# Scatter stage of a graph kernel: eight summed tiles instead of nine, and gate arguments made by two engines

### What is the reference?

```python
cdiff = jnp.abs(curvature[row] - curvature[col])[:, None]
gate = jax.nn.sigmoid(cdiff * W_curv[:, 0] + b_curv)
msg = x[col] * gate
summed = jax.ops.segment_sum(msg, row, num_segments=N)
cnt = jax.ops.segment_sum(jnp.ones((msg.shape[0], 1), msg.dtype), row, num_segments=N)
...
sums = jax.ops.segment_sum(edge_attr, src, num_segments=n_nodes)
```

### What does the change do?

Eight tiles of a chunk are summed and 19 scattered. ScalarE computes curvature difference times weight, 27 activations of 64 columns a chunk, and VectorE adds the bias in 9 pieces after it has made the one-hots of the next chunk. Some VectorE instructions are split into shorter ones. The products of the last two summed tiles of a chunk are issued in the next chunk's step, between the look-up and the extras.

```diff
-SUMMED = 9
+SUMMED = 8
+LATE = 2
+SHORT = 3
+PAIR = 2
...
+                        act.wait_ge(diff_ready, i + 1)
+                        act.wait_ge(rows_made, i)
+                        for j in range(TC):
+                            ins = nc.scalar.activation(gate[:, j, :], w_curv[:], ACT.Copy, scale=diff[:, j:j + 1])
+                        ins.then_inc(weighed, 1)
                         act.wait_ge(arg_ready, i + 1)
                         nc.scalar.activation(gate[:], gate[:], ACT.Sigmoid).then_inc(gate_ready, 1)
...
-                        v.tensor_scalar(sum_hots[:, (k * SUMMED + i) % HOTS, :], col_id[:, 0:FULL * 512],
-                                        src_c[:, bass.ds(c * TC + (SENT + i), 1)], None,
-                                        ALU.is_equal).then_inc(sum_hot_made, 1)
+                        for n0, n in pieces(FULL * 512, FULL * 256):
+                            ins = v.tensor_scalar(sum_hots[:, (k * SUMMED + i) % HOTS, n0:n0 + n], col_id[:, n0:n0 + n],
+                                                  src_c[:, bass.ds(c * TC + (SENT + i), 1)], None, ALU.is_equal)
+                        ins.then_inc(sum_hot_made, 1)
...
+                        for t0, n in pieces(SUMMED, 2 * SHORT):      # rest_hot: was one instruction
+                        for t0, n in pieces(SUMMED, SHORT):          # hot_hi: was one instruction
...
-                        for t0, n in pieces(SUMMED, GR):             # leave_rest and low_part
+                        for t0, n in pieces(SUMMED, PAIR):
...
+                        for t0, n in pieces(TC, PIECE):              # hot_lo, picked, curv_src: were one instruction each
...
-                        for i in range(TC):
-                            ins = v.scalar_tensor_tensor(out=gate[:, i, :], in0=w_curv[:], scalar=diff[:, i:i + 1],
-                                                         in1=b_curv[:], op0=ALU.mult, op1=ALU.add)
+                        dve.sem_inc(diff_ready, 1)
+
+                    def add_bias(c):
+
+                        dve.wait_ge(weighed, c + 1)
+                        for t0, n in pieces(TC, GR):
+                            ins = v.tensor_tensor(gate[:, t0:t0 + n, :], gate[:, t0:t0 + n, :],
+                                                  bc(b_curv[:].unsqueeze(1), [P, n, D]), ALU.add)
                         ins.then_inc(arg_ready, 1)
...
                         if not last:
                             find(i + 1, 1 - k, link, first)
+                        add_bias(i)
                         before_hot(6)
...
-                        node_products(c, k, 12 + SENT * 3, SUMMED * 3 * FULL)
+                        node_products(c, k, 12 + SENT * 3, (SUMMED - LATE) * 3 * FULL)
+
+                    def late_products(c, k):
+
+                        node_products(c, k, (SUMMED - LATE) * 3 * FULL, SUMMED * 3 * FULL)
...
                             look_up(i + 1)
+                        if not first:
+                            late_products(i - 1, 1 - k)
                         extras(i, k)
```

More of the change, by code:

```diff
@@ L67 @@
 NGT = (NA + TG - 1) // TG
-assert CENTRE <= 2048 and 2 * NA % RING == 0 and EP >= E and TC % GR == 0 and SENT % 2 == 0 and 2 * SUMMED % HOTS == 0 and 2 * SENT % NT == 0
+assert CENTRE <= 2048 and 2 * NA % RING == 0 and EP >= E and TC % GR == 0 and 2 * SUMMED % HOTS == 0
 NEAR_GROUPS = ((0, 13), (13, NA))
@@ L766, in program @@
                 sem(n) for n in ("curv_loaded", "fill_turned", "fill_masked", "fill_scanned", "tile_loaded"))
+            diff_ready, weighed = sem("diff_ready"), sem("weighed")
             wchain, arg_ready, gate_ready, rows_made = (sem(n) for n in ("wchain", "arg_ready", "gate_ready", "rows_made"))
@@ L900, in extra_hots @@
                             dve.wait_ge(extra_used, c)
[L901 to L905, removed]
+                        for t0, n in pieces(SUMMED, 2 * SHORT):
+                            at = bass.ds(c * TC + (SENT + t0), n)
+                            ins = v.tensor_tensor(rest_hot[:, t0:t0 + n, :],
+                                                  bc(col_id[:, FULL * 512:N].unsqueeze(1), [P, n, REST]),
+                                                  bc(src_c[:, at].unsqueeze(2), [P, n, REST]), ALU.is_equal)
+                        ins.then_inc(extra_made, 1)
+                        for t0, n in pieces(SUMMED, SHORT):
+                            at = bass.ds(c * TC + (SENT + t0), n)
+                            ins = v.tensor_tensor(hot_hi[:, t0:t0 + n, :], bc(count_h[:].unsqueeze(1), [P, n, NB]),
+                                                  bc(src_hi[:, at].unsqueeze(2), [P, n, NB]), ALU.is_equal)
+                        ins.then_inc(extra_made, 1)
                     def add_extra(c):
@@ L924, in low_part @@
                         dve.wait_ge(split_held, c * 2 + 2)
-                        for t0, n in pieces(SUMMED, GR):
+                        for t0, n in pieces(SUMMED, PAIR):
                             ins = v.tensor_tensor(row_parts[:, k, t0:t0 + n, 2, :],
@@ L939, in find @@
                             dve.wait_ge(extra_used, c - 1)
-                        link(v.tensor_tensor(hot_lo[:, k, :, :], bc(count_h[:, 0:NA].unsqueeze(1), [P, TC, NA]),
-                                             bc(src_lo[:, bass.ds(c * TC, TC)].unsqueeze(2), [P, TC, NA]), ALU.is_equal))
+                        for t0, n in pieces(TC, PIECE):
+                            ins = v.tensor_tensor(hot_lo[:, k, t0:t0 + n, :], bc(count_h[:, 0:NA].unsqueeze(1), [P, n, NA]),
+                                                  bc(src_lo[:, bass.ds(c * TC + t0, n)].unsqueeze(2), [P, n, NA]),
+                                                  ALU.is_equal)
+                        link(ins)
                     def compare(c, k, i0, i1):
@@ L966, in curvature @@
                         dve.wait_ge(pick_held, c * 2 + 2)
-                        link(v.tensor_tensor(picked[:], picked[:], hot_lo[:, k, :, :], ALU.mult))
-                        v.tensor_reduce(curv_src[:, k, :], picked[:], AX, ALU.add).then_inc(pick_used, 1)
+                        for t0, n in pieces(TC, PIECE):
+                            ins = v.tensor_tensor(picked[:, t0:t0 + n, :], picked[:, t0:t0 + n, :],
+                                                  hot_lo[:, k, t0:t0 + n, :], ALU.mult)
+                        link(ins)
+                        for t0, n in pieces(TC, PIECE):
+                            ins = v.tensor_reduce(curv_src[:, k, t0:t0 + n], picked[:, t0:t0 + n, :], AX, ALU.add)
+                        ins.then_inc(pick_used, 1)
                         dve.wait_ge(pick_used, c + 1)
@@ L1014, in before_hot @@
                         def before_hot(j):
-                            if not first:
+                            if not first and j < SUMMED:
                                 node_hot(i - 1, 1 - k, j)
@@ L1148, in _ @@
                     step(NCH - 1, 1, NCH // 2 - 1, last=True)
+                    late_products(NCH - 1, 1)
                     no_sums(False).then_inc(node_sums, 1)
@@ L1161, in _ @@
                 def _(pool):
+                    turns = [len(range(i, 2 * SENT, NT)) for i in range(NT)]
                     with pool.Fori(0, NCH // 2) as g:
@@ L1169, in _ @@
                                 at = k * SENT + i
-                                pool.wait_ge(table_done[at % NT], g * (16 * 2 * SENT // NT) + 16 * (at // NT + 1))
+                                pool.wait_ge(table_done[at % NT], g * (16 * turns[at % NT]) + 16 * (at // NT + 1))
                                 pool.sem_inc(stepped, 1)
@@ L1177, in _ @@
                     for i in range(NT):
-                        pool.wait_ge(table_done[i], 16 * (1 + NCH * SENT // NT))
+                        pool.wait_ge(table_done[i], 16 * (1 + NCH // 2 * turns[i]))
         res = sb_top("res", [NB, NA, D])
```

### Where does the old version spend its time?

The page is one execution under the profiler, slowest core; times in us unless marked ns, Lnnn a source line. Parts: engine busy times, 40 slices in busy tenths (PEclk is TensorE's granted clock), DMA queues, the critical chain, the costliest instruction groups (busy, mean ns, idle before and its releaser), DMA issues. The chain is left out here.

```text
span 6559.7 us, 163897 instructions
## 1 busy us (share of the span) xinstructions
PE 5716.5 (87%) x63149; PEld 4163.2 (63%) x63149; DVE 5353.5 (82%) x10132; ACT 2749.4 (42%) x2184; POOL 4495.7 (69%) x3877
## 2 busy tenths in 40 slices
PE   1899999995799988999799997999889996699995
PEld 0455555552677766777577775777667775455554
DVE  4888888883599978999699996999789996766663
ACT  0333333331255554555355553555445553233331
POOL 3678887883377766777577775777667773477771
PEclk7999999997799988999799997999889997789886
DMA  8655555553133332333233332333323332122220
GB/s 291 111 95 100 97 101 100 93 85 73 47 117 115 119 109 81 116 125 117 77 115 117 115 120 74 115 117 123 103 80 126 117 115 73 41 80 75 77 80 24
DMA packets 393044, 664.69 MB, mean 101 GB/s; under 512 B 203832, under 2 KB 274275, under 8 KB 372120
## 3 DMA queue, kind: packets, MB, share of 16 engines
q0 software_dynamic: 185408, 160.08, 14.5%
q1 hardware_dynamic: 181092, 206.03, 11.5%
q10 hardware_dynamic: 26382, 296.81, 11.2%
HBM read 290.85 MB, written 371.77 MB: 101 GB/s over the span
## 5 line engine op out<-in xcount | busy, mean ns | idle before, releaser
L241 POOL DMA_INDIRECT sage_edges_got<-h_rows,all_index x2550 | 2603.4, 1021 | 1080.0 <-issue 1077.2
L299 PE MATMUL sage_edges_ps_feat<-sage_edges_hots,all_parts 125*64 125x320 bf16 x45000 | 3123.2, 300 | 186.9 <-DVE sage_edges_hots L263 178.4
L299 PEld LDWEIGHTS sage_edges_ps_feat<-sage_edges_hots,all_parts 125*64 125x64 bf16 x45000 | 2566.2, 110 | 725.8 <-DVE sage_edges_hots L263 263.3
L263 DVE TENSOR_SCALAR sage_edges_hots<-all_picked_src,all_node_id 125x1280 bf16<-125x1280 f16 x3750 | 1881.5, 566 | 118.0 <-PE sage_edges_ps_feat L299 58.6
L1172 POOL DMA_INDIRECT table<-scatter_sums,scatter_to_row x540 | 1101.2, 2039 | 307.0 <-ACT scatter_sums L845 170.4
L1100 PE MATMUL scatter_ps_node<-scatter_sum_hots,scatter_row_parts 128*128 128x512 bf16 x4860 | 1155.3, 381 | 38.3 <-DVE scatter_sum_hots L893 38.3
L1383 ACT ACTIVATE sage_edges_both<-sage_run_max 128x1728 f32<-128x1728 f32 x150 | 497.1, 3314 | 709.4 <-DVE sage_run_max L1415 705.0
L241 POOL DMA_INDIRECT last_edges_got<-h_rows,all_index x570 | 575.1, 1009 | 316.0 <-issue 297.5
L1100 PEld LDWEIGHTS scatter_ps_node<-scatter_sum_hots,scatter_row_parts 128*128 128x128 bf16 x4860 | 473.5, 98 | 496.2 <-DVE scatter_sum_hots L893 52.6
L1386 ACT ACTIVATE sage_edges_both<-sage_run_sum 128x1728 f32<-128x1728 f32 x150 | 495.9, 3306 | 504.7 <-DVE sage_run_sum L1415 504.7
L1415 DVE TENSOR_TENSOR_SCAN sage_run_max<-sage_edges_mask_max,sage_edges_ps_work 128x1792 f32<-128x1792 bf16 x150 | 583.0, 3887 | 5.2
(11 more groups left out here) (353 smaller groups left out, 4593.5 us busy)
## 6 DMA issues: line engine op xcount, KB each, us to landing
scan_rows<-sage_edges_both ACTq DMA_DIRECT2D x150, 1728.0 KB
all_picked_src<-by_tile SPq DMA_DIRECT2D x180, 320.0 KB
sage_edges_got<-h_rows,all_index POOLq DMA_INDIRECT x2550
first_rows<-prep_zero SPq DMA_DIRECT2D x30, 877.5 KB
scatter_filled<-first_rows SPq DMA_DIRECT2D x30, 877.5 KB
scatter_rows<-in_edge SPq DMA_DIRECT2D x30, 864.0 KB, 6.1
sum_rows<-last_edges_both ACTq DMA_DIRECT2D x30, 864.0 KB
scatter_tile_hi<-hi_by_tile SPq DMA_DIRECT2D x30, 843.8 KB
```

The costliest lines, as they stand in the source:

```text
L241: pool.indirect_dma_start(got[:, k, i, :], None, rows, bass.IndirectOffsetOnAxis(ap=index[:, k, i:i + 1], axis=0)).then_inc(self.gathered[ ...
L263: nc.vector.tensor_scalar(hots[:, (k * NA + a) % RING, :], tile_src[0:NB, k, PICKED - self.xt:PICKED, :].rearrange("b t e -> b (t e)"), no ...
L299: return nc.tensor.matmul(ps_feat[side * D:(side + 1) * D, q, 0:SPAN], parts[:, a, s, :], hots[:, (k * NA + a) % RING, at:at + SPAN], star ...
```

### How long did it take before?

| | us |
|---|---|
| median of 3 runs | 6561.32 (6558.0 to 6570.38) |
| profiled execution | 6561.49 |
| its span | 6559.7 |
| 14 chunks of the scatter stage, 799.8 to 1433.0 us | 633.2 |
| in these: PE busy | 603.83 |
| DVE busy | 555.00 |
| POOL busy | 522.13 |
| ACT busy | 216.71 |

### Faster or slower?

Change in run time: +0.85%.

The changed kernel takes 6620.07 us (median of 4 runs, 6614.02 to 6634.77), the kernel before 6565.85 us in the same comparison: ratio 1.0085, 95% interval 1.0071 to 1.0099, slower by 0.85%. I forecast 6525 us. The profiled execution spans 6617.0 us against 6559.7 us.

A forecast was written before the change was run, and what follows sets the result against it. GpSimd was to bound the scatter stage at 44 us a chunk instead of 45.2 us, beside TensorE's 41.5 us and VectorE's 43 us; 30 x 1.2 = 36 us less gave 6525 us, range 6465 to 6580 us.

The forecast's parts named there:

- TensorE loses 3.9 us and could do a chunk in 41.5 us: Scatter stage, TensorE: one summed tile less saves 18 products, 3.9 us; alone that would allow about 41.5 us a chunk.
- The late products fill the time before the extras: Scatter stage, TensorE: the late products fill the time it would wait for the extras; no separate size given.
- VectorE's chain gets 2 us shorter: Scatter stage, VectorE from gate arguments to gated rows: about 2 us shorter, 43 us a chunk, ScalarE's activations running alongside.
- GpSimd becomes the limit at 44 to 45 us a chunk: Scatter stage, GpSimd: nineteenth scatter adds 2.1 + 0.3 us; 45 us if long scatters stay, expected chunk 44 us.
- Shorter pieces take half of the long scatter away: GpSimd's long scatter, 7.95 us against 1.55 us during gating: shorter VectorE pieces remove half of 6.4 us, GpSimd needs 42 us.
- The way I named to a slower kernel: Nine bias additions on VectorE delay a second GpSimd scatter about 3 us: 47 us a chunk, 6615 us; slower given 0.18.

### Why was the prediction wrong?

Main cause: summing eight tiles instead of nine takes 3.9 us of products a chunk from TensorE, but the rows that its next products (the extras) need come hardly earlier from VectorE. TensorE idles 5.9 us a chunk ahead of the extras, its granted clock in the stage falls from 0.99 to 0.92, and the first products after the idle time run at half speed (six in 2.74 us instead of 1.46 us). They are the ones on which the loop between the two engines turns, as VectorE waits for the slots of the one-hots that they free: 3.2 us a chunk before, 5.0 us after. With 22 products of zeros a chunk added in that idle time, and nothing else changed, the clock was 1.00, this wait 2.9 us, and the changed kernel took 6563.85 us instead of 6620.07 us, ratio to the kernel before 1.0004 (0.9994 to 1.0013).

- "TensorE loses 3.9 us and could do a chunk in 41.5 us": the work did go, but the step priced what is left at full clock. It left out that TensorE, standing idle in every chunk, is granted the lower one afterwards. This is the step that failed. The kernel before with eight tiles summed and no other change took 6611.24 us, 49 us more than its comparison; with 12 filler products a chunk, 6578.08 us.
- "The late products fill the time before the extras": they did not. They ran from 800.27 to 808.21 us, and TensorE still waited 2.78 and 3.33 us behind them. Moving products about leaves their amount as it is, and here 6 us of work a chunk were missing. Without late products nothing was run, so their own effect stays open.
- "VectorE's chain gets 2 us shorter": the wait in it was put at nothing. Over 13 chunks VectorE is busy 39.6 us a chunk before and 38.2 us after, 1.4 us less, but it waits 2.3 us a chunk (32.2/14) for ScalarE, so the chain is 0.9 us longer, and 1.8 us more of waiting for slots comes on top: 2.7 us, close to the 2.5 us by which the chunk grew. I had ScalarE's 27 activations run beside the one-hots; they take 6.55 us, and VectorE has 3.75 us of work to put beside them. The short pieces were mis-sized too: they are 19 more instructions a chunk, and with them VectorE is busy 2.2 us a chunk more (41.0 us against 38.9 us in the two kernels with eight tiles and the gate arguments on VectorE), not 1 us. With the gate arguments back on VectorE the kernel took 6594.42 us, 26 us less than the changed one. At a clock of 0.99 to 1.00, with filler products, the kernels with and without the detour took 6563.85 us and 6570.01 us, so there its cost is not to be seen. But this chain is why the kernel with the full clock gained nothing: VectorE still waited 2.6 us a chunk for ScalarE, more than the change had taken off its work.
- "GpSimd becomes the limit at 44 to 45 us a chunk": not in the changed kernel, where it waited 4.3 us a chunk (60.6/14) for ScalarE's copies. It was the next limit where the detour is absent: in the kernel before with eight tiles and filler products it filled 583 of 600 us, VectorE waited 32.8 us for it, and a chunk took 45.9 us. The 44 us of the forecast also followed from none of its own terms, which gave 41.5 us for TensorE, 43 us for VectorE and 42 or 45 us for GpSimd.
- "Shorter pieces take half of the long scatter away": they did not shorten it. There is one scatter of over 5 us in each of the 13 chunks from 800 to 1400 us; its mean was 6.9 us before (5.9 to 8.9 us from chunk to chunk, so that the 7.95 us of one chunk was a poor base) and 7.2 us after. The others fell from 1.79 to 1.64 us, which made up for the nineteenth scatter.
- The way I named to a slower kernel, the bias additions holding up a second scatter, did not occur: the scatters at 843.39 and 845.25 us, under the bias, took 1.55 and 1.62 us. Its 6615 us stands near the measured time by luck.

That the changed kernel with the clock given back lies inside my range, to 6580 us, confirms nothing either: the gain that I forecast is not there.

What the three parts cost, in order from the kernel before: eight tiles alone 49 us; with the short pieces and late products on top 32 us (6594.42 us less 6562.4 us), so these gained some 17 us together; with the detour over ScalarE 54 us (6620.07 us less 6565.85 us). The order matters: with nine tiles summed and all the rest of the change the kernel took 6640.43 us, 78 us more than before at a clock of 0.97, with TensorE waiting 30.1 us in 600 us for one-hots against 19.5 us before. What the rest costs there beside the clock stays open.

### What carries over to other kernels?

When work is taken from an engine that is nearly full, ask who feeds it, and where it will stand still instead. If that place is TensorE, and the first products after the gap are ones that another engine waits for, price them at the lower clock before counting any gain: here 2.1 us in the chunk shown against 3.9 us of products saved. A cheap test for such a loss is to fill the gap with products of zeros: if the kernel with more work gets faster, and the products behind the gap run at full speed again, it was the clock. And two steps on the same loop do not add: behind each removed wait stood the next one, 45.4 to 45.9 us a chunk in three different kernels. A size read from one chunk, as the long scatter's here, should be checked on a dozen.

### What did the runs show of the hardware?

- Behind two gaps of 2.78 us and 3.33 us, with 0.64 us of small products between them, TensorE's products ran at about half speed in the changed kernel. Behind a single gap of 3.04 us, in the kernel with eight tiles alone, they did too (five recorded products in 2.34 us). Behind gaps of 0.71 and 0.75 us, with the filler products, they ran at full speed (six in 1.46 us). The length of the last gap did not decide it alone: in the kernel with nine tiles and the rest changed, the 512-column products soon after a gap of 1.69 us ran at half speed (five recorded in 2.26 us, at 867.82 us), and ahead of that gap stood nine small products; in the kernel with eight tiles alone, products behind gaps of 1.25 us (18 in 4.06 us) and 2.61 us (53 recorded in 11.83 us) ran at full speed, with large products ahead of both gaps.
- 27 activations of 128x64 float32 took 6.55 us on ScalarE, 0.24 us each, against 5.45 us for the same 27 pieces with the bias on VectorE. Moving short instructions to the idle engine made the step longer.
- The new activations brought a second table load of 1283 ns per two chunks: 14 in 14 chunks, 7 of them ahead of the new copy with a scale and 7 ahead of the sigmoid, where the kernel before, which also uses copies and a sigmoid in this loop, has 7, all ahead of the sigmoid. The Trainium skill (ScalarE: Activation LUTs, What ACT_TABLE_LOAD costs) has about 1283 ns for the load, and the trace agrees; it delayed the first activation by 837.09 - 836.58 = 0.5 us in the chunk shown.
- GpSimd's long scatter comes once a chunk, before and after, and starts while VectorE multiplies gates and rows (pieces of 128x192 float32); it can outlast them (806.23 to 813.70 us, the pieces 805.15 to 809.11 us). Under the bias additions of the same size in float32 no scatter was long. With nine tiles and the rest changed there were only 5 in 600 us, of 9.94 to 11.01 us. What sets these apart was not tried.
